# In one chunk of eight, the high part of the softmax weights is cast on VectorE from the full exponential instead of computed by a second exponential on ScalarE

**Profiler page.** One profiled execution on the slowest core, in us unless ns is written; L12 is line 12 of the kernel. 1 busy time (PEld: TensorE's weight loads), 2 busy tenths in 40 slices (PEclk: granted clock), 3 DMA queues, 4 the chain that ended last, 5 costly groups with the idle time before them and its releaser, 6 DMA issues.

```text
span 656.9 us, 25339 instructions; the slowest of 8 cores (651.4 to 656.9 us)
## 1 busy us (share of the span) xinstructions
PE 547.6 (83%) x10325; PEld 464.0 (71%) x10325; DVE 536.0 (82%) x1834; ACT 451.4 (69%) x1187; POOL 367.8 (56%) x418
## 2 busy tenths in 40 slices
PE   0588456789888988988898889888987899999994
PEld 0465134577777777777777777776776799999993
DVE  2788687688888888888888888888884689888886
ACT  1599265778887888788878887888788344444442
POOL 2288355777887788778877887787778000000000
PEclk9999665999999999999999999999999899999998
DMA  7900000000000000000000000000000021111111
GB/s 155 216 7 2 0 1 1 1 2 2 3 2 2 2 4 2 2 2 2 3 2 2 2 2 4 2 2 2 3 2 3 10 51 43 32 31 28 32 32 26
DMA packets 12808, 11.98 MB, mean 18 GB/s; under 512 B 2705, under 2 KB 12690, under 8 KB 12690
## 3 DMA queue, kind: packets, MB, share of 16 engines
q1 hardware_dynamic: 12258, 10.33, 7.0%
q10 hardware_dynamic: 432, 0.02, 0.0%
HBM read 6.15 MB, written 4.19 MB: 16 GB/s over the span
## 4 chain that ended last, share of the span: by engine, by line
PE 56%; ACT 23%; DVE 9%; issue 6%; POOL 1%; DVEq 0%; ACTq 0%; POOLq 0%
PE bank L1095 19%; ACT probs L850 8%; ACT probs_hi L848 7%; PE bank L1031 7%; PE bank L1116 6%; PE bank L1132 6%; PE bank L1016 6%; PE bank L1154 4%; PE bank L1042 3%; DVE chunk_max L513 3%; ACT g_n L827 2%; PE bank L1044 2%; ACT t_o L890 1%; ACT t_ig L875 1%; PE bank L1169 1%
## 5 line engine op out<-in xcount | busy, mean ns | idle before, releaser
L350 POOL TENSOR_TENSOR probs_lo<-probs,probs_hi 128x512 f16<-128x512 f32 x256 | 291.8, 1164 | 62.5 <-ACT probs L850 62.2
L513 DVE TENSOR_REDUCE chunk_max<-bank 128x1 f32<-128x512 f32 x256 | 175.4, 685 | 30.7 <-PE bank L1016 28.1
L848 ACT ACTIVATE probs_hi<-bank 128x512 f16<-128x512 f32 x256 | 161.8, 632 | 13.8 <-PE bank L1031 12.9
L850 ACT ACTIVATE probs<-bank 128x512 f32<-128x512 f32 x256 | 163.8, 640 | 0.0
L1031 PE MATMUL bank<-queries,keys 128*128 128x128 f16 x1024 | 103.9, 226 | 35.5 <-ACT probs L850 34.3
L1095 PE MATMUL bank<-l_hi,U_lo 128*128 128x128 f16 x672 | 131.4, 219 | 0.0
L1095 PE MATMUL bank<-l_lo,U_hi 128*128 128x128 f16 x672 | 130.0, 219 | 0.0
L1095 PE MATMUL bank<-l_hi,U_hi 128*128 128x128 f16 x672 | 129.9, 219 | 0.0
L1016 PE MATMUL bank<-keys,queries 128*128 128x512 f16 x256 | 102.8, 401 | 18.3 <-DVE chunk_max L513 17.7
L1031 PEld LDWEIGHTS bank<-queries,keys 128*128 128x128 f16 x1024 | 67.0, 101 | 56.4 <-ACT probs L850 53.2
L1042 PE MATMUL bank<-vals,probs_hi 128*128 128x66 f16 x1024 | 95.2, 194 | 13.4 <-POOL probs_lo L350 12.9
(11 more groups left out here) (200 smaller groups left out, 1465.7 us busy)
## 6 DMA issues: line engine op xcount, KB each, us to landing
x_all<-in_x_dram SPq DMA_DIRECT2D x16, 256.0 KB, 8.3
out_dram<-y_out SPq DMA_DIRECT2D x64, 64.0 KB, 2.1
V_raw<-in_L_ffn_V_i_dram SPq DMA_DIRECT2D x1, 256.0 KB, 7.7
U_raw<-in_L_ffn_U_i_dram SPq DMA_DIRECT2D x1, 256.0 KB, 7.7
V_raw<-in_L_ffn_V_c_dram SPq DMA_DIRECT2D x1, 256.0 KB, 6.8
U_raw<-in_L_ffn_U_c_dram SPq DMA_DIRECT2D x1, 256.0 KB, 7.0
V_raw<-in_L_ffn_V_o_dram SPq DMA_DIRECT2D x1, 256.0 KB, 5.7
U_raw<-in_L_ffn_U_o_dram SPq DMA_DIRECT2D x1, 256.0 KB, 6.0
```

The source lines that it names most:

```text
L350: pool.tensor_tensor(probs_lo[:, k % PARTS, :], probs[:, k % FULL, :], probs_hi[:, k % PARTS, :], ALU.subtract).then_inc(low_done, 1)
L513: V.tensor_reduce(chunk_max[:, c:c + 1], (peak_ps if u else first_peak_ps)[:, :], AX.X, ALU.max).then_inc(peak_read, 1)
L848: A.activation(probs_hi[:, k % PARTS, :], score_ps[k % 2][:, :], ACT.Exp, bias=LN_SHIFT, scale=score_scale)
L850: A.activation(probs[:, k % FULL, :], score_ps[k % 2][:, :], ACT.Exp, bias=LN_SHIFT, scale=score_scale).then_inc(exp_done, 1)
```

**Old kernel.**

- median of 3 runs: 657.65 us (657.35 to 658.76)
- the profiled execution: 658.81 us, its slowest core's span 656.9 us
- spans of the eight cores: 651.4 to 656.9 us
- TensorE busy: 547.6 us (83%)
- VectorE (DVE) busy: 536.0 us (82%)
- ScalarE (ACT) busy: 451.4 us (69%)
- GpSimd (POOL) busy: 367.8 us (56%)
- probs_hi, probs on ScalarE: 256 each, mean 632 and 640 ns
- probs_lo on GpSimd: 256, mean 1164 ns

**Reference program.**

```python
def _L0_conv_ref(x, Wq, bq, Wk, bk, Wv, bv, Wo, bo):     # x normalised over channels
    q, k, v = relu(x @ Wq + bq), relu(x @ Wk + bk), relu(x @ Wv + bv)   # (B, 4096, 32)
    attn = softmax(einsum('bnd,bmd->bnm', q, k), axis=-1)
    return relu(einsum('bnm,bmd->bnd', attn, v) @ Wo + bo)

def step(carry, xs):                                      # the recurrence, 4096 steps
    h, c = carry
    i, f, o = (sigmoid(x_ + h @ V_) for each gate); g = tanh(xg_t + h @ V_c)
    c_new = h * c + i_t * g_t
    h_new = o_t * tanh(c_new)

x = x + _L0_conv_ref(_ln_c(x), ...)
t = x as tokens; t = t + _L0_ffn_ref(_ln_t(t), ...)
```

**Modification.** In slot 4 of each tile (the fifth chunk) ScalarE no longer computes `probs_hi`. VectorE copies `probs` into it with a cast to float16, right after its row-maximum reduction of that slot and ahead of `attended`, and signals `high_cast`; GpSimd waits for that signal too before it subtracts.

```diff
+    CAST = (4,)
...
-        swept = sem("swept")
+        swept, high_cast = sem("swept"), sem("high_cast")
...
             def low_weights(u, c):
                 k = CHUNKS * u + c
                 pool.wait_ge(exp_done, k + 1)
+                if c in CAST:
+                    pool.wait_ge(high_cast, len(CAST) * u + CAST.index(c) + 1)
                 wait(pool, mixed_chunk, k - PARTS + 1)
                 pool.tensor_tensor(probs_lo[:, k % PARTS, :], probs[:, k % FULL, :], probs_hi[:, k % PARTS, :], ALU.subtract).then_inc(low_done, 1)
...
+            def cast_high(u, c):
+
+                k = CHUNKS * u + c
+                dve.wait_ge(exp_done, k + 1)
+                wait(dve, mixed_chunk, k - PARTS + 1)
+                V.tensor_copy(probs_hi[:, k % PARTS, :], probs[:, k % FULL, :]).then_inc(high_cast, 1)
...
                 tokens(u, c, 0)
                 for tile, k in peak_of(u, c):
                     read_peak(tile, k)
+                if c in CAST:
+                    cast_high(u, c)
                 tokens(u, c, 1)
...
                 act.wait_ge(scored, k + 1)
                 wait(act, mixed_chunk, k - PARTS + 1)
-                A.activation(probs_hi[:, k % PARTS, :], score_ps[k % 2][:, :], ACT.Exp, bias=LN_SHIFT, scale=score_scale)
+                if c not in CAST:
+                    A.activation(probs_hi[:, k % PARTS, :], score_ps[k % 2][:, :], ACT.Exp, bias=LN_SHIFT, scale=score_scale)
                 wait(act, low_done, k - FULL + 1)
                 A.activation(probs[:, k % FULL, :], score_ps[k % 2][:, :], ACT.Exp, bias=LN_SHIFT, scale=score_scale).then_inc(exp_done, 1)
```

**Outcome.** Slower: a run takes 1.2% more time than it did.

The changed kernel is slower: the ratio of its time to that of the kernel before, run on the same chip, is 1.0115, with a 95% interval of 1.0096 to 1.0134. On 657.65 us that is 665.2 us, or 7.6 us more (6.3 to 8.8). The execution that was profiled (670.31 us) had a lower TensorE clock on cores 0 to 3, so what follows is read on core 5 (span 659.7 us) and core 4 (660.7 us), whose mean clocks, 0.957 and 0.954, are like those before. Lines of the kernel before are those of core 5, where no other is named.

The account below looks back on a forecast made before the run. It took the 13.15 us tile ring to go through VectorE's gapless run to l_mv, not ScalarE's fifth chunk: removal gains nothing, the cast adds 31 x 0.2 = 6 us to 657.65, forecast 664.0 us, range 660.0 to 670.0.

Parts of the forecast that it names:

- The exponential taken off ScalarE buys nothing there: ScalarE, fifth chunk: 0.48 us a tile removed only lengthens its idle time, since the norm still waits for l_mv.
- The cast costs 0.2 us a tile, less than its own 0.41 us: VectorE, between row-maximum reduction and reciprocal: overlap of about 0.08 us, reciprocal moves from 305.47 to near 305.66.
- The bound of 0.35 us a tile, "if little overlaps": VectorE's cast ahead of the reciprocal: upper cost of 0.35 us a tile, at most 11 us in all.
- 31 tiles at 0.2 us, 6 us, 664.0 us: Whole kernel: some 31 tiles run the ring of engine waits, each 0.2 us longer, giving the 664.0 us forecast.
- The strongest other way: TensorE's score, inputs and state products are the gate, starting up to 0.48 us earlier: about 650 us; chance of faster 0.10.
- The 0.25 us a tile of that sum: Gain per tile if TensorE's line is the gate: 657.65 - 31 x 0.25 = 650 us.
- The case of casts as slow as 0.79 us: VectorE's copies as slow as the slowest cast of keys, 0.79 us, would give 670 us.
- Its 670 us: Kernel time claimed if every VectorE copy took 0.79 us; also the upper end of the forecast range.

**Why the prediction was right, and the term that it missed.**

The main cause of the 7.6 us (6.3 to 8.8): the cast lies in a run of VectorE's work without gaps, whose end (l_mv, the mean and variance that the tile's norm needs) is what GpSimd, then ScalarE's norm, and with it the next tile wait for. It lengthens each tile from 13.15 to 13.34 us. With the cast alone added, into a tile that nobody reads, and both exponentials kept, the period is the same 13.34 us and the kernel takes 1.0102 of before (1.0084 to 1.0119).

- *The exponential taken off ScalarE buys nothing there.* Right. With that exponential alone taken away and nothing added, the ratio is 1.001 (0.9993 to 1.0026) and the period 13.14 us. In the changed kernel ScalarE's wait before the norm grew from 0.69 to 1.20 us.
- *The cast costs 0.2 us a tile, less than its own 0.41 us.* Right: the cast takes 0.42 us, the way from the row-maximum reduction to the reciprocal behind it grew from 0.74 to 0.94 us, and the period by 0.19 us. Part of the cast overlaps its neighbours, and the reciprocal had been waiting for TensorE's projection, which ended 0.04 us ahead of it before and 0.24 us ahead of it now. The bound of 0.35 us a tile, "if little overlaps", was not needed.
- *31 tiles at 0.2 us, 6 us, 664.0 us.* The mechanism is right and the sum came out within 1.2 us of the measured 665.2 us, in part by luck: it counted too many tiles and left out two things that cost time. Of the 31 intervals between one l_mv and the next, only 27 grew by 0.19 us, which makes 5.1 us; the three at the end did not take part (on core 5 two of them grew by less than 0.1 us together, and the last differs by up to 1.3 us from core to core in either kernel). The second interval grew by 0.95 us: in the third tile TensorE's wait for GpSimd grew from 1.07 to 1.26 us, its granted clock fell to the lower of its two levels for about 3 us, and the tile lost 0.95 us instead of 0.19. The cast added alone does the same; with the cast begun only in the fifth tile the clock stays at 1.00 there, and the ratio is 1.0071 (1.0045 to 1.0097). So the dip of the clock follows from the casts of the first tiles; that it is the longer wait that the clock answers to is not shown. 5.1 + 0.95 is 6.1 us. The tiles ahead of the first l_mv cost some time too: from ScalarE's first exponential to that l_mv it was 34.5 to 36.3 us on the eight cores before, 35.8 to 36.0 us on cores 4 to 7 of the changed kernel, 36.0 to 37.0 us with the cast added alone, and 34.5 to 36.2 us with the cast begun in the fifth tile, in one execution each. On cores 4 to 7 the changed kernel takes 0.6 us more in the mean, which is less than the cores differ among themselves before. What is left lies within the interval of 6.3 to 8.8 us.
- *The strongest other way: TensorE's line is the true gate, the delay on VectorE is swallowed, and the time falls to 650 us.* It fell with the kernel in which only the exponential is taken away (ratio 1.001): nothing was gained. The 0.25 us a tile of that sum had no row behind it. The case of casts as slow as 0.79 us did not come about: all 32 casts of core 5 took 415 to 426 ns, and GpSimd stands idle when they run. Its 670 us was a wrong sum: by the prediction's own steps such a cast delays the reciprocal by 0.57 us a tile, 18 us in all, and the time would have been near 675 us.
- The trace of before had named the gate, but reading the same chain one step further misled, in a forecast made after the result. Behind the norm ScalarE runs without a gap, and the cast for the eighth chunk, the first one there, was expected to win 9 to 15 us. It lost (ratio 1.013, 1.0107 to 1.0152): that cast took 1.23 us on VectorE, since GpSimd was subtracting when it began. Taking that exponential away with nothing added brings only 0.09 us a tile (0.9973, 0.9959 to 0.9987). ScalarE was not the only one that was late. The next scores, which wait for GpSimd's low part, were there only 0.11 us before ScalarE was ready for them (311.07 against 311.18 in the trace of before). And VectorE's next operation, the cell of the recurrence, began 0.49 us earlier but took 0.82 us instead of 0.34: in both kernels it ends about 0.15 us behind the same subtraction of GpSimd. How the limit is shared between the two is open.

**What to carry to other kernels.**

Before work is moved from one engine to another, ask of both places which wait ends last behind them. An engine with idle time elsewhere (VectorE had 0.48 and 0.83 us in each tile) is still no free place inside the run that others wait for, and a gapless engine gains only down to the next wait that ends nearly as late. To price such a move, add the work alone and remove the work alone, each in its own kernel, and compare the period of one landmark instruction from tile to tile: it showed a difference of 0.08 us in 13 us here. Look too at what GpSimd is doing when the moved work would run on VectorE: the same cast took 0.42 us in one slot and 1.23 us in another.

**What the runs showed of the hardware.**

- A cast from float32 to float16 in SBUF on VectorE and an instruction of GpSimd hold each other up. The same cast of 128x512 took 0.42 us with GpSimd idle and 1.23 us when GpSimd's subtraction had begun before it. The other way round, a 128x1 operation of GpSimd that started 0.20 us before the end of a cast took 0.42 us instead of 0.34, a loss of less than those 0.20 us. The Trainium skill, page "SBUF — State Buffer", section "Who interferes with whom", says that a copy or cast in a two-port mode shares a port pair with GpSimd and that whoever issues first keeps it for the whole instruction. By that rule the cast waits for the end of the subtraction under way, if it runs in such a mode, and the trace agrees: the cast ends 0.29 us behind it.
- An operation of VectorE with two inputs in SBUF (the cell of the recurrence, 128x128) was drawn out in the same way: begun 0.67 us before the end of a subtraction of GpSimd it took 0.82 us, begun 0.18 us before that end 0.34 us, and it ended about 0.15 us behind the subtraction both times. With GpSimd idle (behind the cast for the eighth chunk) it took 0.29 us.
- TensorE's clock can turn a small delay into a larger one. With the spare cast placed behind l_mv, four cores of one execution lost 0.75 us in the third tile, with a mean granted clock of 0.83 over the 10 us around it, and four lost nothing of it, with a clock of 1.00; no interval lay between.
